# Expert results scattered to token order instead of gathered from block order

## The diff under test

The routing keeps the token table apart for the four choices and makes a second table from it, DST: the row of the result store, choice * 2048 + token, to which each row of a block goes. Slots without a token get a number over 16,000 in both tables, so that the row gather and the scatter leave them out. GpSimd scatters each block's result by DST, six blocks behind its weight gathers, in place of SyncE's plain store. The tail reads each tile's four rows a token with one plain transfer of 1 MB on SyncE's queue, which also carries x and the output. One wait for the second table is added on GpSimd and on ScalarE.

```diff
@@ -80,7 +80,8 @@
     xn_d = nc.dram_tensor("xnr", [L, D], BF16, kind="Internal").ap()
-    y_d = nc.dram_tensor("y", [NB * 128, D], BF16, kind="Internal").ap()
+    y_d = nc.dram_tensor("y", [4 * L, D], BF16, kind="Internal").ap()
+    y4_d = y_d.rearrange("(j l) d -> l j d", j=4)
 
...
@@ -145,7 +147,7 @@
         xf += [af(VV + i * 1024, 1024) for i in range(6)]
-        yg = [[ab(XNT + i * 2048 + j * 512, 512) for j in range(4)] for i in range(4)]
+        yt = [ab(XNT + i * 2048, 2048).rearrange("p (j d) -> p j d", j=4) for i in range(4)]
         sz = [af(43008 + i * 1024, 1024) for i in range(2)]
...
@@ -262,20 +265,25 @@
 
-            for i in range(NB):
-                s, r = ORDER[i]
-                b = PER * s + r
-                if i == 76:
-                    sync.wait_ge(t_y, STEP[0, PER - 1] + 1)
-                    load_xf(0, 4)
-                if i == 77:
-                    sync.wait_ge(t_y, STEP[1, PER - 1] + 1)
-                    load_xf(4, 8)
-                sync.wait_ge(a_ye, i + 1)
-                sync.wait_ge(v_ye, i + 1)
-                sync.dma_start(out=y_d[b * 128:(b + 1) * 128, :], in_=yb[i % NY]).then_inc(d_ys[i % NY], 16)
-            load_xf(8, NT)
+            def load_y(t):
+                sync.dma_start(out=yt[t % 4], in_=y4_d[t * 128:(t + 1) * 128]).then_inc(d_yg[t % 4], 16)
+
+            sync.wait_ge(t_y, STEP[0, PER - 1] + 1)
+            load_xf(0, 4)
+            sync.wait_ge(t_y, STEP[1, PER - 1] + 1)
+            load_xf(4, 8)
+            sync.wait_ge(t_y, NB)
+            for q in range(NY):
+                sync.wait_ge(d_ys[q], 16 * ((NB - q + NY - 1) // NY))
+            for t in range(4):
+                load_y(t)
+            load_xf(8, 12)
             for t in range(NT):
+                if t + 4 < NT:
+                    sync.wait_ge(t_z, t + 1)
+                    load_y(t + 4)
+                    if t < 4:
+                        load_xf(t + 12, t + 13)
                 sync.wait_ge(v_f, t + 1)
...
@@ -302,7 +310,20 @@
                     out=xrow[i % NX], out_offset=None, in_=xn_d,
-                    in_offset=bass.IndirectOffsetOnAxis(ap=TOK[:, b:b + 1], axis=0)).then_inc(d_xr[i % NX], 16)
+                    in_offset=bass.IndirectOffsetOnAxis(ap=TOK[:, b:b + 1], axis=0),
+                    bounds_check=lim, oob_is_err=False).then_inc(d_xr[i % NX], 16)
+
+            lim_y = gpsimd.to_reg(4 * L - 1)
+
+            def results(i):
+                s, r = ORDER[i]
+                b = PER * s + r
+                gpsimd.wait_ge(a_ye, i + 1)
+                gpsimd.wait_ge(v_ye, i + 1)
+                gpsimd.indirect_dma_start(
+                    out=y_d, out_offset=bass.IndirectOffsetOnAxis(ap=DST[:, b:b + 1], axis=0),
+                    in_=yb[i % NY], in_offset=None,
+                    bounds_check=lim_y, oob_is_err=False).then_inc(d_ys[i % NY], 16)
 
...
@@ -358,19 +380,11 @@
                     down_weights(i - 1)
+                if i >= 6:
+                    results(i - 6)
             down_weights(NB - 1)
-            gpsimd.wait_ge(v_sl, 1)
-            for q in range(NY):
-                gpsimd.wait_ge(d_ys[q], 16 * ((NB - q + NY - 1) // NY))
-            gpsimd.wait_ge(t_y, NB)
-            for t in range(NT):
-                if t >= 4:
-                    gpsimd.wait_ge(t_z, t - 3)
-                for j in range(4):
-                    gpsimd.indirect_dma_start(
-                        out=yg[t % 4][j], out_offset=None, in_=y_d,
-                        in_offset=bass.IndirectOffsetOnAxis(ap=SLI[:, t * 4 + j:t * 4 + j + 1], axis=0)
-                    ).then_inc(d_yg[t % 4], 16)
+            for i in range(NB - 6, NB):
+                results(i)
 
...
@@ -512,9 +526,10 @@
                 for j in range(4):
-                    mm = tensor.matmul(bank(7, 80), oha[c % 2][:, j * 128:(j + 1) * 128],
+                    mm = tensor.matmul(bank(7, 80, j * 80), oha[c % 2][:, j * 128:(j + 1) * 128],
                                        ohb[c % 2][:, j * 80:(j + 1) * 80],
-                                       start=(c == 0 and j == 0), stop=(c == NT - 1 and j == 3))
+                                       start=(c == 0 and j == 0), stop=(c == NT - 1 and j == 3),
+                                       skip_group_check=True)
                 mm.then_inc(t_tok, 1)
...
@@ -636,14 +651,14 @@
             def z_sum(t):
-                tensor.wait_ge(d_yg[t % 4], 64 * (t // 4 + 1))
+                tensor.wait_ge(d_yg[t % 4], 16 * (t // 4 + 1))
                 tensor.wait_ge(v_dg, 4 * (t + 1))
                 if t >= 4:
                     tensor.wait_ge(a_z, t - 3)
                 for h in range(2):
                     for j in range(4):
                         mm = tensor.matmul(bank((t % 4) * 2 + h), dg[t * 4 + j],
-                                           yg[t % 4][j][:, h * 512:(h + 1) * 512],
+                                           yt[t % 4][:, j, h * 512:(h + 1) * 512],
                                            start=(j == 0), stop=(j == 3))
...
@@ -897,7 +912,24 @@
                 vector.wait_ge(t_tok, NT)
-                vector.tensor_copy(TOK, bank(7, 80)).then_inc(v_tok, 1)
+                tj = bank(7, 320).rearrange("p (j b) -> p j b", b=80)
+                own(vector.reduce_sum(EB, bank(7, 320).rearrange("p (j b) -> p b j", b=80), axis=AX.X))
+                own(vector.scalar_tensor_tensor(out=JV.rearrange("p (j b) -> p j b", b=80), in0=tj, scalar=0.5,
+                                                in1=base4[:, :, None].broadcast_to([128, 4, 80]),
+                                                op0=ALU.is_gt, op1=ALU.mult))
+                done()
+                ts(PADV, EB, 0.5, ALU.is_lt, 20000.0, ALU.mult)
+                done()
+                own(vector.scalar_tensor_tensor(out=EB, in0=EB, scalar=-1.0, in1=PADV, op0=ALU.add, op1=ALU.add))
+                done()
+                vector.tensor_copy(TOK, EB).then_inc(v_tok, 1)
+                own(vector.reduce_sum(EQ, JV.rearrange("p (j b) -> p b j", b=80), axis=AX.X))
+                done()
+                ts(EQ, EQ, -2048.0, ALU.mult, 6144.0, ALU.add)
+                done()
+                tt(EB, EB, EQ, ALU.add)
+                done()
+                vector.tensor_copy(DST, EB).then_inc(v_dst, 1)
 
...
@@ -1212,7 +1244,7 @@
     cst[:, C_B4:C_B4 + 4] = 3 - np.arange(4)
-    cst[:, C_TID:C_TID + 16] = idx[:, None] + 128.0 * np.arange(16)[None, :]
+    cst[:, C_TID:C_TID + 16] = idx[:, None] + 1.0 + 128.0 * np.arange(16)[None, :]
     cst[:, C_RC:C_RC + 256] = np.tile((np.arange(16) > 0), 16)
...
```

More of the change, by code:

```diff
@@ L119, in build_program @@
         BIG = af(OT + 4096, 1280)
+        PADV, JV = af(OT + 6144, 80), af(OT + 6224, 320)
         EB, EQ = af(OT + 6912, 80), af(OT + 6992, 80)
@@ L176, in build_program @@
         o += 608
-        TOK = af(o, 80).bitcast(U32)
-        o += 80
+        TOK, DST = af(o, 80).bitcast(U32), af(o + 80, 80).bitcast(U32)
+        o += 160
         SUMS, SQS, ST16 = af(o, 32), af(o + 32, 32), af(o + 64, 16)
@@ L181, in build_program @@
         gshift = af(o + 128, 8)
+        assert o + 136 <= ARENA_W
         ident, ustr, blk = cst[:, 0:128], cst[:, 128:256], cst[:, 256:384]
@@ L214, in build_program @@
         v_eps, v_one, v_sbz = sem("v_eps"), sem("v_one"), sem("v_sbz")
-        v_oh, v_tok = sem("v_oh"), sem("v_tok")
+        v_oh, v_tok, v_dst = sem("v_oh"), sem("v_tok"), sem("v_dst")
         v_h, v_ht, v_ye, v_s16, v_gv, v_on, v_s, v_dg = (sem("v_h"), sem("v_ht"), sem("v_ye"), sem("v_s16"),
@@ L326, in _ @@
                 rows(i)
+            gpsimd.wait_ge(v_dst, 1)
             convert(24, 32)
@@ L1129, in o_evict @@
                 if i == 24:
-                    scalar.wait_ge(v_tok, 1)
+                    scalar.wait_ge(v_dst, 1)
                 scalar.activation(oT[hp][:, g * 512:(g + 1) * 512], bank(6), AF.Copy, accum_out=SUMS[:, i:i + 1])
```

## What the kernel has to compute

```python
def _L0_ffn_ref(x, router_weight, router_bias, w_gate, w_up, w_down):
    ...
    combine = _route(xf, router_weight, router_bias)   # [tokens, 16], 4 nonzero in each row
    out = jnp.zeros_like(xf)
    for e in range(E):
        g = xf @ w_gate[e].T
        u = xf @ w_up[e].T
        y_e = jax.nn.silu(g) * u @ w_down[e].T
        out = out + combine[:, e:e + 1] * y_e
    return out.reshape(B, S, H)

xn = _layernorm(x, axis=-1)
s = _L0_attn_ref(xn, ...)
g = _silu(_L0_ffn_ref(xn, ...))
x = x + s * g
```

## The kernel as it stood

| what | value |
|---|---|
| time of the profiled execution | 999.03 us |
| span of its slowest core (core 0) | 997.5 us; the others 968.0 to 992.0 us |
| busy: TensorE, VectorE, ScalarE, GpSimd | 84%, 38%, 35%, 32% |
| busy share of the DMA engines, 600 to 800 us | 0.74 |
| the same, 880 to 900, 940 to 970, 970 to 998 us | 0.94, 0.94, 0.70 |
| last eviction of a block ends | 894.0 us |
| first gather of the tail, first matmul of the tail | 899.1 us, 911.7 us |

### One profiled run, no edit

How to read it: one execution, slowest core, us unless ns; L and a number is a source line. 1 busy time by engine, 2 the same in 40 slices (tenths; PEclk the granted TensorE clock), 3 DMA queues, 4 the chain that set the end, 5 groups by cost and what they waited for, 6 DMA issues and landing times.

```text
span 997.5 us, 16543 instructions; the slowest of 8 cores (968.0 to 997.5 us)
## 1 busy us (share of the span) xinstructions
PE 834.4 (84%) x5216; PEld 412.7 (41%) x5314; DVE 383.5 (38%) x848; ACT 348.9 (35%) x597; POOL 324.1 (32%) x348
## 2 busy tenths in 40 slices
PE   1789998988997899999879999969999849972544
PEld 1334354545554344555434555525555425530111
DVE  3324147888753352333212233312332212240454
ACT  1324345555566222333323333313333313320221
POOL 0000011020111411445434455524455414307774
PEclk9899999999997999999989999979999979995787
DMA  8999899999999999796998375994566993769996
GB/s 211 267 273 258 150 104 102 99 103 157 132 124 103 187 189 251 179 213 153 252 225 199 91 175 152 204 248 131 121 178 151 210 229 85 180 235 328 307 294 237
DMA packets 64226, 186.76 MB, mean 187 GB/s; under 512 B 23632, under 2 KB 24912, under 8 KB 57616
## 3 DMA queue, kind: packets, MB, share of 16 engines
q0 software_dynamic: 40384, 125.65, 67.2%
q1 hardware_dynamic: 23760, 60.06, 17.4%
HBM read 529.81 MB, written 50.07 MB: 581 GB/s over the span
## 4 chain that ended last, share of the span: by engine, by line
PE 59%; DMA 18%; issue 6%; DVE 6%; POOL 5%; SPq 4%; ACT 1%; DVEq 0%; POOLq 0%; ACTq 0%
PE parena L557 11%; DMA arena<-wgu,arena 11%; PE parena L566 11%; PE parena L590 11%; PE parena L614 6%; POOL arena L370 5%; PE parena L425 4%; PE parena L393 3%; PE parena L434 3%; DMA arena<-wdb,arena 3%; PE parena L547 3%; PE parena L401 2%; DMA arena<-xT 2%; DVE arena L664 2%; SPq L229 1%
## 5 line engine op out<-in xcount | busy, mean ns | idle before, releaser
L557 PE MATMUL parena<-arena 128*128 128x512 bf16 x603 | 155.3, 394 | 38.8 <-DMA arena<-wgu,arena 34.9
L566 PE MATMUL parena<-arena 128*128 128x512 bf16 x632 | 152.3, 384 | 0.0
L1016 DVE TENSOR_TENSOR arena<-arena,parena 128x512 bf16<-128x512 f32 x79 | 54.3, 688 | 246.7 <-PE parena L566 243.5
L590 PE MATMUL parena<-arena 128*128 128x512 bf16 x607 | 143.9, 379 | 5.6 <-DMA arena<-wdb,arena 3.0
L303 POOL DMA_INDIRECT arena<-xnr,arena x79 | 76.3, 966 | 200.3 <-PE parena L547 176.9
L1155 ACT COPY arena<-parena 128x1024 bf16<-128x1024 bf16 x79 | 79.9, 1012 | 122.4 <-PE parena L547 122.4
L295 POOL DMA_INDIRECT arena<-wgu,arena x79 | 78.9, 998 | 76.0 <-PE parena L566 40.3
L557 PEld LDWEIGHTS parena<-arena 128*128 128x128 bf16 x632 | 60.0, 100 | 99.7 <-issue 46.3
L1168 ACT ACTIVATE arena<-parena 128x512 f32<-128x512 f32 x79 | 47.2, 597 | 147.8 <-PE parena L557 147.7
L1022 DVE CAST arena<-parena 128x512 bf16<-128x512 f32 x79 | 54.7, 692 | 113.5 <-PE parena L590 113.5
L566 PEld LDWEIGHTS parena<-arena 128*128 128x128 bf16 x632 | 62.9, 100 | 77.7 <-issue 5.8
(11 more groups left out here) (121 smaller groups left out, 878.9 us busy)
## 6 DMA issues: line engine op xcount, KB each, us to landing
y<-arena SPq DMA_DIRECT2D x79, 256.0 KB, 7.4
arena<-x SPq DMA_DIRECT2D x32, 512.0 KB, 14.6
wdb<-wd POOLq DMA_DIRECT2D x32, 512.0 KB, 10.2
arena<-xT SPq DMA_DIRECT2D x8, 1024.0 KB, 17.8
out<-arena SPq DMA_DIRECT2D x16, 512.0 KB, 5.0
arena<-wqk POOLq DMA_DIRECT2D x8, 512.0 KB, 11.3
xnr<-arena SPq DMA_DIRECT2D x16, 256.0 KB, 13.4
arena<-wv POOLq DMA_DIRECT2D x2, 1024.0 KB, 14.0
```

Source lines behind the costliest of these rows:

```text
L557: mm = tensor.matmul(bank(0), xb[i % 2][:, k * 128:(k + 1) * 128], wg[s][:, k * 512:(k + 1) * 512], start=(k == 0), stop=(k == NK - 1))
L566: mm = tensor.matmul(bank(1), xb[i % 2][:, k * 128:(k + 1) * 128], wu[s][:, k * 512:(k + 1) * 512], start=(k == 0), stop=(k == NK - 1))
L590: mm = tensor.matmul(bank(3 + h), ht[i % 2][:, q * 128:(q + 1) * 128], wd[s][:, q * 1024 + h * 512:q * 1024 + (h + 1) * 512], start=(q == ...
```

## Forecast, written ahead of the run

TensorE was taken to pace the expert blocks at 5.85 us each, and the DMA engines to set the tail's end. 998.8 - 8 (weight waits) + 1.5 (routing) - 7 (tail) = 985 us, range 970 to 998.

## Measured

New time over old: 1.0116, so slower.

The kernel after took 1013.84 us against 1000.61 us, medians of ten runs each; the ratio is 1.0116 (95% interval 1.009 to 1.0142). It was forecast faster and became slower by about 1.2%, and 1013.84 us lies above the range.

The account below looks back on a forecast made before the run.

Parts of the forecast that it names:

- I take 8 us off the 34.9: Expert stage: TensorE's 34.9 us in eight waits for gate and up weights was to shrink by 8 us.
- Both reasons given: Expert stage: stores leave SyncE's queue, so reloads no longer share engines with later stores; 1,920 padding rows are not moved.
- A fourth issue brings GpSimd to about 5.2 us a block, still under 5.85 us: Expert stage: GpSimd's fourth issue was to use up slack, staying below TensorE's block time of 5.85 us.
- The strongest way to slower: Expert stage: GpSimd's loop grows to 6.1 us, 79 blocks cost 20 us, giving 1011 us; slower overall had chance 0.11.
- Rival causes of the longer time: From the experiments, no chances given: rows skipped by bounds (A), scattered writes (B), GpSimd's two waits for evictions (C).
- Tail, minus 7 us: Tail, 894 to 997.5 us, DMA-bound: same bytes, 5 us from cheaper result reads, about 2 us from an earlier first sum.
- cheaper reads of the results: Tail: half of the 10.5 us between the indirect and SyncE queues at equal bytes was to be saved, 5 us.
- an earlier first sum: Tail: results are read ahead of x, so the first sum starts earlier, gaining about 2 us.
- Routing, plus 1.5 us: Routing: some ten more VectorE operations ahead of the row table were to cost 1.5 us.

Follow-up runs that it names:

- five kernels with four issues: Changed kernel 1.010, without skipping 1.020, and stores on SyncE plus empty issue: 128 indices 1.022, 16 indices 1.023, 16 without added waits 1.024 (ratios to before).
- the three with three: Changed kernel with stores back on SyncE, ratio 0.989; the same plus GpSimd's two added waits, 0.981; changed kernel without most down-weight issues, 0.960.

## Review

### Why the prediction was wrong

The main cause: the change puts a fourth indirect DMA issue a block on GpSimd's queue, and with four the signals from TensorE to ScalarE and VectorE arrive late on one die of the chip, at places where TensorE then waits for those engines. On the slowest core ScalarE, when idle, started its copy 0.91 us after the row transposes that it waits for (mean of 65 blocks), against 0.15 us on a core of the other die and on all cores before. On the late die this mean is at least 0.39 us a core in each of the five kernels with four issues, and at most 0.29 us in each of the three with three; TensorE waited there at least 17.5 us a core for ScalarE and VectorE (400 to 860 us) with four issues, and at most 4.3 us with three. With the stores put back on SyncE, which leaves three issues, the kernel took 992.4 us, 1.1% less than before the change and 22.2 us less than the changed kernel on the same chip (1014.6 us); with an empty fourth issue added to that, which moves no data, it took 1025.6 us. These 33 us outweigh what the change gains.

- **Expert stage, "I take 8 us off the 34.9" of waits for weights: right in kind, too small, and on one die only.** On core 0 of the chip of the forecast, whose signals stayed prompt, the waits fell from 34.9 to 16.9 us, and the last eviction came 18.4 us earlier. Both reasons given bear on it, the padding left out and the stores taken from SyncE: on the prompt die of another chip TensorE's waits for weights, added up over four cores, were 14.0 us in the changed kernel, 42.1 us with all rows moved, and 29.4 us with the stores on SyncE.

- **"A fourth issue brings GpSimd to about 5.2 us a block, still under 5.85 us": right, and not the point.** On the prompt die the blocks keep 5.85 us with the fourth issue in place. The step that failed is the one behind it: that an issue which fits GpSimd's idle time is free for the other engines. The sum had no term for it, and it cost 33 us where it was added without a scatter. The strongest way to slower that was named had the right part, the fourth issue, and the time it gave (1011 us) was close by luck: its mechanism was GpSimd's loop growing past the block time. On the late die GpSimd itself waits for late signals: 105.1 us before its row gathers on the slowest core, against 52.2 us on a core of the prompt die.

- **Rival causes of the longer time are out.** Without any skipped row the kernel was 2.0% slower than before the change. With the scatter kept and the down-weight issue left out, three issues a block, it took 963.9 us, 4.0% faster than before the change. With GpSimd's two added waits but no fourth issue it was 1.9% faster; with an empty issue and no added waits 2.4% slower. An empty issue of 16 indices cost as much as one of 128 (ratios 1.0225 and 1.0224). The added waits do make signals late by themselves, on two cores and behind the gate matmuls, but TensorE hardly waited for what those signals start. Nor is it a wait of the result buffers for the scatter: the kernels with the empty issue store from SyncE, as before the change, and are as slow.

- **What stays open is how an issue holds up a signal.** Neither the bytes moved nor the number of indices decides it; the instruction, its small packets and their completions were not taken apart, since the empty issue adds 31 packets a block to GpSimd's queue with 128 indices and 34 with 16. The Trainium skill, in "DMA: Bandwidth & Descriptors", section "SWDGE vs HWDGE vs iDMA", says that GpSimd computes a pair of descriptors for each operation and appends them to rings in SBUF; no run here shows the rings. A rival that no run tests is the recording itself: every execution that shows signals was recorded, and in each the die with late signals is the one that lacks records of signals ("remote" in the waits). The volume of records alone does not explain it: on the prompt die 60 blocks left 4,199 to 4,724 of them a core in the changed kernel and 4,479 to 4,644 before. Nor does their loss go with lateness everywhere: with the down-weight issue left out one die kept 6,683 to 6,880 records a core against 8,499 to 8,515 on the other, and its copies started 0.15 to 0.16 us after the transposes all the same. What the fourth issue costs without recording is not known.

- **Tail, minus 7 us (5 for cheaper reads of the results, 2 for an earlier first sum): the size was about right, the split was not.** On the four cores with prompt signals the time from the last eviction to the end fell by 2.8 to 10.0 us, 6.1 us in the mean, and nearly all of it is time in which the DMA engines are busy (mean of the 16):

| core | tail before and after, us | DMA engines busy in it, us | moved, MB | busy us per MB |
|---|---|---|---|---|
| 0 | 103.5, 98.8 | 92.6, 89.7 | 30.4, 29.4 | 3.04, 3.05 |
| 1 | 105.2, 98.3 | 93.7, 86.4 | 30.1, 29.4 | 3.11, 2.94 |
| 2 | 110.2, 100.2 | 95.8, 86.6 | 30.5, 29.4 | 3.15, 2.95 |
| 3 | 101.2, 98.4 | 90.7, 87.0 | 30.5, 29.4 | 2.97, 2.96 |

  About 1 MB less is left to move after the last eviction, which is worth about 3 us by these figures (an estimate), and on two of the four cores a MB became cheaper, by 5 to 6%; on the other two, core 0 among them, it did not. The first sum does begin earlier, 9.6 us after the last eviction on core 0 (875.6 to 885.2 us) instead of 17.7 us (894.0 to 911.7 us). But the DMA engines are nearly idle in the first 5 us of the new tail (busy share 0.13, against 0.99 before), so no gain is shown for that term.

- **Routing, plus 1.5 us: not seen apart.** The first gate matmul moved from 317.6 to 321.9 us on core 0 and from 320.2 to 316.8 us on core 1.

### What to carry to other kernels

Idle time on GpSimd is not free room for more indirect DMA issues: in recorded runs of this kernel a fourth one a block cost 33 us, though it fitted. Count the issues in a block, and look at the idle time between a producer's end and its consumer's start on every core before and after adding one; what counts is a late start that TensorE then waits for. Look at all cores of a run by die, since a gain of about 20 us on four of them was hidden behind a loss on the other four. Where a plain store serves, leave it on SyncE's queue, or take another issue off GpSimd's for the one that you add.

### What the runs showed that was not expected

- One die of a chip had late signals and the other hardly any, and which one changes with the chip: cores 4 to 7 on the chip of the forecast, cores 0 to 3 on the two chips of the experiments. The clock is the same on both (0.949 and 0.951 in the changed kernel).
- The lateness was there in a small measure before the change, on the same cores and behind the same pattern. The timeline of core 7 before the change has the gate matmuls end at 601.49 us, 0.41 us after the third issue of a burst had started, and ScalarE's silu start 1.58 us later; on most blocks it is 0.15 us:

```profile
599.82 1.67 PE L557 MATMUL parena<-arena 128*128 128x512 bf16 x7
...
601.08 0.99 POOL L295 DMA_INDIRECT arena<-wdb,arena  x1 [0.27 <-issue]
...
603.07 0.60 ACT L1168 ACTIVATE arena<-parena 128x512 f32<-128x512 f32 x1 [2.79 <-PE parena L557]
```

- The kernel before shows by itself that the lateness goes with the crowding of issues. Take ScalarE's copies behind the row transposes and silus behind the gate matmuls, started from idle on its cores 4 to 7, by the number of indirect issues that GpSimd began in the 4 us before the matmuls ended. With none to two issues all 347 came within 0.45 us of that end (means 0.14 to 0.16 us); with three, 41 of 251 came later (mean 0.36 us). On its cores 0 to 3 none did (means 0.14 to 0.15 us).
- From three issues to four the lateness moves to another place in the block. On the worst core before, 17 of 77 silus came over 0.45 us after the gate matmuls and none of 67 copies after the row transposes; on core 3 of the changed kernel it was 9 of 69 silus and 42 of 65 copies. A copy on which TensorE then waited is the one 1.94 us after the transposes' end, shown above.
- The Trainium skill, in "Perfetto Trace Analysis", section "Tensor Engine Instruction", says that a matmul's reported end is estimated and that its semaphore update is pushed when PSUM acknowledges the write. The 0.15 us of the prompt cores agrees with an estimate that is near; the 0.91 us of the late die comes after that end, by the same instructions.
